# A four-layer audio tower: layer 3 attention fed by half batches, and layer 0's side work cut into small pieces

### What does this kernel compute?

```python
def layernorm(x, eps=1e-05):
    return (x - mean(x)) / sqrt(var(x) + eps)

h = tdnn(x)                                   # (4, 746, 128)
h = h + attn0(layernorm(h)); h = h + moe0(layernorm(h))
h = h + attn1(layernorm(h)); h = h + moe1(layernorm(h))
h = h + attn2(layernorm(h)); h = h + moe2(layernorm(h))   # 16 experts, top 2
h = h + attn3(layernorm(h)); h = h + ffn3(layernorm(h))

def attn3(x, W_qk, W_v, b_v):                 # causal, one head
    scores = einsum('bid,de,bje->bij', x, W_qk, x) / sqrt(128)
    scores = scores + (j - i) * 0.5
    attn = softmax(where(j > i, -inf, scores), axis=-1)
    v = einsum('bjd,ed->bje', x, W_v) + b_v
    return einsum('bij,bje->bie', attn, v)

def attn0(x, w_q, w_k, w_v, w_out, b_out):    # 8 heads of 64
    q, k, v = x @ w_q, x @ w_k, x @ w_v
    return softmax(q @ k.T / sqrt(64)) @ v @ w_out + b_out
```

### What was edited?

In layer 3, a half of a batch (3 tiles) becomes the unit: its results are added, its statistics, its normed rows, its transposes and its projection are each a job of `side3(s)`, and the scores and the values wait for the half that they need, at tiles 0 and 3. The projection of a half now stands directly ahead of the scores of the step, and half 0 always uses ring `turn[0]` for `u`, `turn[1]` for `v`. GpSimd's order is written out in `norms3`, tile by tile. In layer 0, each norm's VectorE work is cut into six pieces at steps 2, 3, 4, 6, 7 and 8, and the logits' maximum and its index fall to steps 10 and 11.

```diff
+HALF_NORMS3 = [("A3", 0, 0), ("A3", 0, 1), ("A3", 1, 0), ("A3", 1, 1)]
+for _q in range(2, B):
+    HALF_NORMS3 += [("A3", _q, 0), ("F3", _q - 2, 0), ("F3", _q - 2, 1), ("A3", _q, 1)]
+HALF_NORMS3 += [("F3", _q, _i) for _q in range(B - 2, B) for _i in range(2)]
+
+def rows_done(stage, b, half):
+    if stage[1] == "3":
+        return 2 * (norm_count("A3", 0) - 1) + HALF_NORMS3.index((stage, b, half)) + 1
+    return 2 * norm_count(stage, b) - 1 + half
+
+def side3(s):
+
+    jobs = []
+    for q in range(B):
+        m = NT * (q - 1)
+        jobs += [("add", "A3", q, 0, m + 4), ("stats", "A3", q, 0, m + 4), ("rows", "A3", q, 0, m + 5), ("turn", "A3", q, 0, m + 5),
+                 ("project", "A3", q, 0, m + 6),
+                 ("add", "A3", q, 1, m + 7), ("stats", "A3", q, 1, m + 7), ("rows", "A3", q, 1, m + 8), ("turn", "A3", q, 1, m + 8),
+                 ("project", "A3", q, 1, m + 9)]
+    for q in range(B - 1):
+        m = NT * (q + 1)
+        jobs += [("stats", "F3", q, None, m + 5), ("rows", "F3", q, None, m + 6),
+                 ("turn", "F3", q, 0, m + 7), ("turn", "F3", q, 1, m + 7)]
+    return [job for *job, at in jobs if at == s]
...
+STAT0 = 10
+NORM0 = [(STAT0, 2), (STAT0 + 1, 3), (STAT0 + 2, 4), (STAT0 + 3, 6), (STAT0 + 4, 7), (STAT0 + 5, 8), (2, 9)]
...
-        jobs += [(0, "A0", q, m, 4), (1, "A0", q, m, 7), (2, "A0", q, m, 9)]
+        jobs += [(phase, "A0", q, m, at) for phase, at in NORM0]
...
-        jobs += [(0, "F0", q, m, 4), (1, "F0", q, m, 7), (2, "F0", q, m, 9), (3, "F0", q, m + 1, 11), (4, "F0", q, m + 2, 9)]
+        jobs += [(phase, "F0", q, m, at) for phase, at in NORM0]
+        jobs += [(3, "F0", q, m + 1, 11), (4, "F0", q, m + 2, 10), (STAT0 + 6, "F0", q, m + 2, 11)]
     return [(phase, what, q) for phase, what, q, m, at in jobs if (m, at) == (n, r)]
...
-STREAM = {"A1": ((9, 10, 11), (1, 2, 4)), "A2": ((3, 4, 6, 7, 8), (0, 1, 2)), "A3": ((3, 4, 6), (1, 2, 3))}
-PROJECT = NT - 2
+STREAM = {"A1": ((9, 10, 11), (1, 2, 4)), "A2": ((3, 4, 6, 7, 8), (0, 1, 2))}
...
@@ -997,22 +1031,18 @@
 
             pe.wait_ge(loaded["attn3"], n_loads["attn3"])
-            def project3(b, what):
-                if what == 0:
-                    turned("A3", b)
-                for half in range(2):
-                    opened(turn[half])
-                    if what == 0:
-                        ins = mm(turn[half].t[:, 0:HALF], W["wqk3"][:, :], xs(b, half * HALF, HALF))
-                    else:
-                        for j in range(3):
-                            ins = mm(turn[half].t[:, j * P:(j + 1) * P], xs(b, (3 * half + j) * P, P), W["wv3"][:, :])
-                    filled(turn[half], ins, ("A3" + "uv"[what], b, half))
+            def project3(b, half):
+                moved("A3", "norm", b, half)
+                opened(turn[0])
+                filled(turn[0], mm(turn[0].t[:, 0:HALF], W["wqk3"][:, :], xs(b, half * HALF, HALF)), ("A3u", b, half))
+                opened(turn[1])
+                for j in range(3):
+                    ins = mm(turn[1].t[:, j * P:(j + 1) * P], xs(b, (3 * half + j) * P, P), W["wv3"][:, :])
+                filled(turn[1], ins, ("A3v", b, half))
             def scores3(b, t):
-                if t == 0:
-                    for half in range(2):
-                        moved("A3u", b, half)
+                if t % 3 == 0:
+                    moved("A3u", b, t // 3)
                 ring, off = wide[t % 2], (NT - 1 - t) * P
                 parts, w = widths3(t)
...
@@ -1024,9 +1054,8 @@
                 filled(ring, ins, ("S3", b, t))
             def values3(b, t):
-                if t == 0:
-                    for half in range(2):
-                        moved("A3v", b, half)
...
-                project3(0, what)
+            norm_turn("A3", 0, (0,))
             pe.wait_ge(consts_ready, 5)
             for s in range(NTT + 3):
+                for what, stage, q, half in side3(s):
+                    if what == "project":
+                        project3(q, half)
                 if s < NTT:
                     scores3(*divmod(s, NT))
-                if s % NT >= PROJECT and s < NTT - NT:
-                    project3(s // NT + 1, s % NT - PROJECT)
-                side_turns("A3", s)
+                for what, stage, q, half in side3(s):
+                    if what == "turn":
+                        norm_turn(stage, q, (half,))
                 if 2 <= s < NTT + 2:
...
+            def norms3(m):
+                def gather(q, *places):
+                    if q < B:
+                        for t in places:
+                            gather_tiles(m, q, t // 3, (q * NT + t,))
+                gather(0, 0, 1, 2)
+                for q in range(B):
+                    if q:
+                        gather(q, 3, 4)
+                    else:
+                        gather(q, 3)
+                    rsqrt(slice(0, 3))
+                    if q >= 2:
+                        rsqrt()
+                    if q:
+                        gather(q, 5)
+                    else:
+                        gather(q, 4, 5)
+                    gather(q + 1, 0, 1)
+                    rsqrt(slice(3, NT))
+                    gather(q + 1, 2)
+                    shift(3, q)
+                rsqrt()
+                shared_inputs(0)
             def norms(layer):
...
@@ -1352,19 +1415,11 @@
                     ins.then_inc(consts_ready, 1)
                 for what, b in NORMS:
                     if what[1] == str(layer):
-                        if (what, b) == ("F3", B - 1):
-                            continue
                         rsqrt()
-                        if (what, b) == ("F3", 1):
-                            shared_inputs(0)
-                        if layer == 3 and what[0] == "A" and b + 1 < B:
-                            gather_results(m, b + 1, (1,))
                         if layer in (1, 2) and what[0] == "A" and b + 1 < B:
                             gather_results(m, b + 1)
                         if what[0] == "A":
                             shift(layer, b)
-                        if layer == 3 and what[0] == "A" and b + 2 < B:
-                            gather_results(m, b + 2, (0,))
             def distances():
...
-                for half in range(2):
-                    if what == 0:
-                        evac(turn[half], ("A3u", b, half), uT3[:, b % 2, half * HALF:(half + 1) * HALF], turn[half].t[:, 0:HALF],
-                             scale=P ** -0.5)
-                    else:
-                        evac(turn[half], ("A3v", b, half), flat(v3[:, b % 2, 3 * half:3 * half + 3, :]), turn[half].t[:, 0:HALF])
+            def project3(b, half):
...
@@ -1865,16 +1918,18 @@
                 tile_stats(b, range(NT), h)
                 variances()
-            def variances():
+            def variances(tiles=range(NT)):
                 settle()
-                for t in range(NT):
+                for t in tiles:
                     ins = dve.bn_aggr(mv[:, t, :], st[:, t, :])
                 then(ins)
-                dve.tensor_scalar(ve[:, :], mv[:, :, 1], EPS, None, ALU.add).then_inc(var_ready, 1)
-
-            def norm_result(b):
-                rsqrt_var()
-                for t in range(NT):
+                part = slice(tiles[0], tiles[-1] + 1)
+                dve.tensor_scalar(ve[:, part], mv[:, part, 1], EPS, None, ALU.add).then_inc(var_ready, 1)
+            def norm_result(b, tiles=range(NT), first=True):
+                if first:
+                    rsqrt_var()
+                for t in tiles:
                     ins = dve.tensor_scalar(xn[:, b * NT + t, :], h[:, b * NT + t, :],
                                             mv[:, t, 0:1], rstd[:, t:t + 1], ALU.subtract, ALU.mult)
...
                         norm_stats(q)
                     if phase == 1:
                         norm_result(q)
                     if phase == 4:
                         logits(what, q)
+            def side0_norms(g):
+                for phase, what, q in side0(g):
+                    if phase == STAT0:
+                        if what[0] == "F":
+                            for name, half in last_adds["0"]:
+                                moved(name, PAIRS * q + PAIRS - 1, half)
+                        tile_stats(q, range(3), h)
+                    if phase == STAT0 + 1:
+                        tile_stats(q, range(3, NT), h)
+                    if phase == STAT0 + 2:
+                        variances()
+                    if STAT0 + 3 <= phase < STAT0 + 6:
+                        t = 2 * (phase - STAT0 - 3)
+                        norm_result(q, (t, t + 1), t == 0)
+                    if phase == 4:
+                        logits_max(what, q)
+                    if phase == STAT0 + 6:
+                        settle()
+                        logits_index(what, q)
...
@@ -2427,8 +2511,29 @@
 
-            combine_before("A3", 0)
-            norm(0)
```

(95 more changed lines are left out.)

### Where does the old version spend its time?

One profiled execution on the slowest core, in us unless ns is written; L12 is line 12 of the kernel. 1 busy time (PEld: TensorE's weight loads), 2 busy tenths in 40 slices (PEclk: granted clock), 3 DMA queues, 4 the chain that ended last, 5 costly groups with the idle time before them and its releaser, 6 DMA issues. The chain is left out here.

```text
span 1748.1 us, 40605 instructions
## 1 busy us (share of the span) xinstructions
PE 1405.7 (80%) x15056; PEld 1018.7 (58%) x15056; DVE 1107.2 (63%) x2932; ACT 774.2 (44%) x1991; POOL 466.0 (27%) x458
## 2 busy tenths in 40 slices
PE   3899999999974958994948882899278778899896
PEld 2455555555553946773925561899156435688754
DVE  3698988988865436665447867554356143578756
ACT  1555555555521626561225550456134222478711
POOL 4000000000002442201651100454662023434274
PEclk8899999999995979896969995799689889999998
DMA  5324332323314310222224001123114000012211
GB/s 88 91 49 92 72 76 61 88 54 86 74 33 122 69 30 12 84 85 70 62 71 137 19 10 46 51 71 65 44 34 139 19 1 1 20 47 60 48 56 51
DMA packets 99475, 104.27 MB, mean 60 GB/s; under 512 B 18391, under 2 KB 77064, under 8 KB 98774
## 3 DMA queue, kind: packets, MB, share of 16 engines
q1 hardware_dynamic: 89365, 81.36, 17.8%
q0 software_dynamic: 9920, 20.34, 5.0%
HBM read 52.26 MB, written 18.31 MB: 40 GB/s over the span
## 5 line engine op out<-in xcount | busy, mean ns | idle before, releaser
L474 PE MATMUL wide<-shared 128*128 128x128 f32 (+2 forms) x3104 | 434.2, 361 | 33.5 <-ACT shared L1453 19.9
L474 PEld LDWEIGHTS wide<-shared 128*128 128x128 f32 (+2 forms) x3104 | 274.0, 181 | 131.2 <-issue 74.0
L474 PE MATMUL accs<-shared 128*128 (+6 forms) x2762 | 276.0, 266 | 59.0 <-DVE shared L2150 47.2
L474 PEld LDWEIGHTS accs<-shared 128*128 128x128 f32 (+2 forms) x2762 | 252.3, 172 | 71.0 <-issue 43.3
L1453 ACT ACTIVATE shared<-wide,attn_w 128x746 f32<-128x746 f32 x192 | 169.4, 882 | 190.5 <-DVE attn_w L1998 190.3
L1292 POOL DMA_INDIRECT shared<-xs,idx x172 | 177.5, 1032 | 283.5 <-PE turn L742 150.1
L1317 POOL TENSOR_TENSOR rstd<-ve,nhalf 128x6 f32<-128x6 f32 x35 | 47.1, 1346 | 752.0 <-DVE ve L1873 739.1
L1998 DVE TENSOR_REDUCE attn_w<-wide 128x1 f32<-128x746 f32 x192 | 176.7, 920 | 67.3 <-PE wide L474 67.0
L1453 ACT ACTIVATE shared<-wide,shared 128x128 f32<-128x128 f32 x564 | 158.0, 376 | 104.2 <-PE wide L474 70.7
L1973 DVE STREAM_TRANSPOSE shared<-shared 128x768 f32<-128x768 f32 x192 | 185.5, 966 | 0.2 <-ACT shared L1453 0.2
L1309 POOL DMA_INDIRECT shared<-ys,pos_i x138 | 143.4, 1039 | 90.8 <-issue 39.2
(11 more groups left out here) (318 smaller groups left out, 2410.7 us busy)
## 6 DMA issues: line engine op xcount, KB each, us to landing
attn_w<-attn_w SPq DMA_DIRECT2D x128, 96.0 KB, 2.1
w_sh<-attn_w SPq DMA_DIRECT2D x128, 96.0 KB, 2.1
ys<-shared SPq DMA_DIRECT2D x172, 64.0 KB, 1.5
shared<-in_L2w SPq DMA_DIRECT2D x32, 256.0 KB, 5.5
shared<-shared SPq DMA_DIRECT2D x30, 192.0 KB, 3.1
xs<-xn SPq DMA_DIRECT2D x14, 384.0 KB, 3.4
shared<-in_L3w SPq DMA_DIRECT2D x20, 256.0 KB, 5.9
shared<-in_L0w SPq DMA_DIRECT2D x16, 256.0 KB, 5.5
```

Of the source, the lines that this page charges most:

```text
L474: return pe.matmul(o, l, r, start=start, stop=stop)
```

### How long did it take before?

| what | before |
|---|---|
| time, median of 3 runs | 1751.5 us (1751.29 to 1751.99) |
| the profiled execution's own time | 1749.87 us |
| its span | 1748.1 us |
| granted TensorE clock, mean | 0.903 |
| TensorE busy (matmul) | 1405.7 us, 80% |
| VectorE busy | 1107.2 us, 63% |
| ScalarE busy | 774.2 us, 44% |
| GpSimd busy | 466.0 us, 27% |
| gathers of results, L1309 | 138, mean 1039 ns |

### What happened to the run time?

Run time stayed within half a per cent, down by 0.38%.

| what | before | after |
|---|---|---|
| median time | 1751.74 us (1751.29 to 1753.81, 4 runs) | 1744.94 us (1741.76 to 1747.96, 4 runs) |
| the profiled execution's span | 1748.1 us | 1743.8 us |
| granted TensorE clock, mean | 0.903 | 0.901 |
| layer 0's attention, first row maximum to the marker at its end | 469.7 us | 467.8 us |
| layer 3's attention, its start to its end | 135.2 us | 134.5 us |

The ratio is 0.9962, with a 95% interval from 0.9943 to 0.998: 6.8 us faster by the medians, half of what was forecast.

What follows compares the result with a forecast made beforehand. A serial chain, not an engine, was taken to bound the start of layer 3's attention. 1751.5 - 12 (layer 3) - 2 (layer 0) = 1737.5 us, predicted as 1738 us, with 8 chances in 10 for 1730 to 1748.

Steps and rivals of the forecast that it cites:

- 12 us from layer 3: Layer 3's attention: net gain forecast, the sooner start less 4 us given back at its 8 halves.
- the early start: Start of layer 3's attention: half-batch chain gives the first row maximum 15 us sooner, the fourth 16 us sooner.
- the lead should mostly hold to the end of the stage: Layer 3's attention after its start: TensorE and GpSimd about equally loaded, some 20 us a batch each; 15 us mostly kept.
- a hand-over through ScalarE between projection and scores: Layer 3: projection right ahead of its scores, behind the previous tile's exponential; costs 0.5 us at 8 halves, 4 us.
- The forecast's own way to a slower kernel: Layer 3 halves wait 2 us or more each, layer 0 pieces hit full steps; about 1756 us, slower 0.06.
- shorter hold-ups of VectorE: Layer 0's attention: cutting six norms' long VectorE pieces returns 1 to 4 us, taken as 2.
- the piece of statistics: Layer 0's norms: one of the long VectorE pieces to be cut, put at about 2.5 us.

### Why was the prediction half right?

**The main cause.** The kernel became 6.8 us faster (1751.74 to 1744.94 us), and this came from layer 0's small pieces; layer 3's half batches brought nothing that can be measured. With the small pieces alone the kernel took 1747.21 us against 1751.66, 4.45 us faster; with the half batches alone 1751.18 us. The forecast was 12 us from layer 3 and 2 from layer 0, 1738 us. That the measured time still lies within the forecast's 1730 to 1748 us is partly luck: one part brought almost nothing, the other twice what was forecast.

**What held: the early start.** The forecast said that a chain of three tiles would give the first row maximum 15 us sooner and the fourth 16 us sooner. Counted from the start of the stage they came 13.8 and 13.5 us sooner. The mechanism was right, and the sizes nearly.

**The step that failed: "the lead should mostly hold to the end of the stage".** The forecast took 4 us off for a hand-over through ScalarE between projection and scores. The trace shows 1.2 us of TensorE waiting for ScalarE there (0.6 us ahead of the scores, 0.6 ahead of the projections), and the lead shrinks by 13.1 us in two other places. The forecast's own way to a slower kernel had the lead eaten by the loop through ScalarE and by GpSimd's fixed order; it was eaten, but by late rows, by the clock and by the last steps.

First, 7.3 us inside the loop of steps. TensorE runs its instructions in order, and the transposes of a half stand only one step behind the step in which VectorE adds and takes the statistics. The chain of that step was 1.67 us of adds, 1.2 us of statistics, 0.9 us of power, then a row maximum of another tile and 0.9 us of rows; TensorE came to the transposes first and stood there up to 3.5 us. In the loop its waits for the rows went from 16.6 us in 3 to 19.1 us in 7, and its waits for ScalarE's evacuation of the transposes from 0.4 to 2.7 us; other waits for ScalarE became shorter, so that the idle time grew by only 2.0 us. A wait can also cost behind its end. In the changed kernel around the third of the seven, stretches of 2 us (PE, PEld, DVE, ACT, POOL busy; the clock is the third number from the end):

```profile
1278.00:1280.00 2.00, 0.00 (x0) 0.00 (x0) 1.72 (x7) 0.00 (x0) 1.60 (x2) 1.00 0.00 0
1280.00:1282.00 2.00, 1.89 (x15) 1.89 (x16) 0.05 (x1) 1.20 (x4) 1.67 (x3) 0.86 0.11 33
1282.00:1284.00 2.00, 2.00 (x7) 1.39 (x7) 0.35 (x1) 0.08 (x1) 1.84 (x2) 0.50 0.11 33
1284.00:1286.00 2.00, 2.00 (x14) 1.79 (x13) 0.00 (x0) 0.90 (x2) 1.66 (x2) 0.79 0.13 33
```

TensorE stood 2.74 us, and about 1.4 us after it went on the clock fell and stayed at 0.50, which is 1.2 of 2.4 GHz, for some 3 us. By the Trainium skill, "TensorE: Matmul & The Clock Gate", section "HAM oscillation — how this bites in real kernels", waits between bursts of matmuls put the engine back to half clock again and again; the trace agrees for the waits of 3.48, 2.74, 3.32 and 3.32 us, each followed by such a fall, while behind those of 1.67 and 1.61 us the clock stayed at 1.00. Before the change all three waits were followed by a fall. So the falls went from three to four, and with 1.4 to 1.7 us each ((1 - clock) times the busy time) one more of them is the smaller part of the 5.3 us that TensorE is busy longer in the loop.

The larger part is the loop's start. These two stretches run from the first row maximum, before and after the change (the first ends in the wait of 8.04 us, the second just before the clock rises):

```profile
1262.70:1270.50 7.80, 3.20 (x17) 1.84 (x15) 6.45 (x30) 2.60 (x7) 6.46 (x5) 1.00 0.14 34
```

```profile
1244.80:1257.00 12.20, 7.99 (x23) 4.80 (x22) 5.09 (x21) 4.43 (x11) 9.55 (x10) 0.50 0.12 32
```

Before, TensorE had transposed and projected all six tiles ahead of the first scores, with one stop of 0.61 us, and the clock had risen by then. In the changed kernel it came to the first scores with three tiles projected, stood 0.61, 2.99 and 0.61 us until the second half was projected, and the clock stayed at 0.50 until 1257 us: at full clock its 7.99 us would be about 4.0 (an estimate, half of 7.99). Part of this had been lost before too, ahead of the loop, where the second half's matmuls then stood; over the whole stage, with the same 502 matmuls, TensorE is busy 4.7 us longer. That the early start brings this loss is read from the traces; no run took it away.

With the rows of the later halves made one step sooner the waits around batch 1 fell from 3.48 and 2.74 to 1.00 and 0.42 us, the loop from 99.0 to 90.8 us, and the kernel took 1739.75 us. The falls behind waits went from four to two (behind 3.50 and 2.87 us), and TensorE was busy 2.2 us less in the loop; the start stayed as it was, again 7.99 us for 23 matmuls at 0.50.

Second, 5.8 us behind the last row maximum (15.4 us instead of 9.6). The norm of batch 2 ahead of the last mixture had moved from steps 21 to 24 to steps 23 to 25, where no step is left to hide it, and GpSimd's three differences of 1.44 us each now ran at the same time as VectorE's six normed rows of this norm, which took 4.96 us; with the differences ahead of its power they took 1.63. With the norm back at its old steps and the differences ahead of its power the kernel took 1740.7 us, and this stretch 8.4 us. The prediction read neither the new step numbers of this norm nor the new place of the three differences, although the diff shows both.

With both repairs the kernel took 1734.66 us, 15.9 us less than the kernel before in the same series of runs (1750.6 us): that is the size of gain that the forecast had in mind, and more.

**Layer 0: the right sign, the size too small, the reason incomplete.** The forecast took 2 us from shorter hold-ups of VectorE; alone, the pieces gave 4.45 us. VectorE's wait for TensorE's scores fell from 56.4 to 49.2 us between 60 and 500 us. The forecast put the piece of statistics at about 2.5 us; in the trace of the kernel before it took 1.96 us (225.28 to 227.24). The reason that the forecast left out is the clock. Around the six normed rows of a batch, stretches of 2 us, kernel before (rows in one piece at 232.29, 1.59 us):

```profile
234.00:236.00 2.00, 1.05 (x20) 0.30 (x4) 2.00 (x3) 0.97 (x2) 1.77 (x1) 1.00 0.00 0
236.00:238.00 2.00, 1.16 (x8) 1.03 (x10) 2.00 (x6) 1.54 (x4) 0.00 (x0) 0.89 0.02 4
238.00:240.00 2.00, 2.00 (x8) 0.96 (x7) 1.09 (x2) 0.25 (x1) 0.00 (x0) 0.50 0.03 8
```

The changed kernel at the same place (three pieces of 0.56 us):

```profile
232.00:234.00 2.00, 1.45 (x36) 0.57 (x20) 1.99 (x5) 0.97 (x2) 0.43 (x1) 1.00 0.00 0
234.00:236.00 2.00, 1.16 (x8) 0.94 (x10) 2.00 (x6) 1.53 (x4) 1.38 (x1) 1.00 0.01 4
236.00:238.00 2.00, 2.00 (x18) 1.43 (x14) 1.81 (x3) 0.72 (x2) 0.00 (x0) 1.00 0.00 0
```

TensorE is held up in both. With the long piece it stands 1.78 us at once (until 236.84), and the clock falls to 0.50; with the short ones it stands 1.4 us, and the clock stays at 1.00. Between 100 and 500 us the kernel before shows such falls at three places (230, 350 and 440 us), the changed one at one (380 us), where the clock stays low about twice as long. Summed over those stretches of 10 us whose clock is below 0.97, (1 - clock) times their length is 5.1 us before and 3.1 us after, a difference of 2.0; layer 0's loop differs by 1.9 us (469.7 and 467.8). The kernel with only layer 3's part has layer 0's old code and in its profiled execution six places, 10.2 us, and its loop took 474.1 us. All six profiled kernels with the small pieces have 3.1 to 3.4 us of it and stand between 467.6 and 468.9 us, 468.0 on average; the two with the old code average 471.9 us, 3.9 more, near the 4.45 us of the medians. Two executions of the old code are few, and that the falls account for the difference in single executions is read from the traces; no run took them away by themselves.

### What carries over to other kernels?

A chain that is made to start sooner gains only what the schedule behind it keeps: when work is cut into halves, count for each half the steps from its first operation to the in-order engine that consumes it, and leave at least the length of the chain. Re-read the last steps of a loop for side work that slid past the last main operation, and look at what other engines will do at that moment. Read the clock behind each of TensorE's stops, not only their total: here four stops of about 3 us were each paid again in clock, two of 1.6 us were not. And an early start can be a start at half clock: read the clock of the first stretch too.

### What did the runs show of the hardware?

- VectorE's `tensor_scalar` of 128x128 f32 from SBUF to SBUF takes 342 ns, and up to 1479 ns where GpSimd runs a `tensor_tensor` of 128x754 f32 (1440 ns) beside it: six took 4.96 us instead of 1.63. By the Trainium skill, "SBUF — State Buffer", section "Who interferes with whom", the two engines share a pair of ports, and where VectorE's instruction uses it too, in a mode that `tensor_scalar` can enter, one instruction holds it as a whole while the other is blocked; the trace agrees, as the slowest tile is about as long as one operation of GpSimd. The kernel before had the same meeting one norm earlier (3.94 us for six rows at 1333.59), with steps of the loop left behind it.
- The clock fell to 0.50 behind short stops of TensorE too: behind one of 1.78 us in layer 0 of the kernel before, and behind waits of 2.74 to 3.50 us in layer 3. It stayed at 1.00 behind a stop of 1.4 us at the same place of layer 0 in the changed kernel, and behind waits of 1.67 and 1.61 us in layer 3.
- The same layer 0 code showed three falls in one execution and six in another, and took 469.7 and 474.1 us; the kernel before scatters from 1745.77 to 1755.7 us over 23 runs. The clock in layer 0 is only a part of that: the unchanged code between the attentions took 704.1 to 710.7 us.
